# A graph layer with an expert layer on one core: order of VectorE's work in the edge stage, layout of TensorE's sums, gather bounds in a register, the starts of the edge and expert stages

## What was changed

- In the edge stage DVE makes all one-hots of an item straight after the products of the item before and ahead of by_attributes; at least one flush stands ahead of second, the others behind third.
- PE's sums write each operand's 256 columns in a row; ACT's scaling in update (L1288) reads the sums through a view that puts them in the old order.
- The bound of the indices is kept in a register that is set once, in three places (L856, L1197, L1621).
- The clear of the first blocks' semaphores and the barrier (L1880, L1881) go; POOL clears those semaphores after its last gather of the edge stage.
- The four clears of `el` go from POOL to DVE, ahead of its half of the accumulators; SP waits for the first of them ahead of item 0, for the second ahead of item 1, and so on.
- The Silu on one column goes to the end of ACT's nodes block, ahead of its wait for `onto`.
- At update's end SP waits for the scatters and loads the three lists first; the weights of blocks 0 and 1 come behind. The experts' numbers are read from memory ahead of that wait.
- `loaded` is split into `first_in` (constants and w1) and `second_in` (w2); PE's first layer, ACT's shift and the split of w1 wait for the first alone.

The diff, cut to its core:

```diff
+def kept_in_register(eng, name, value):
+    reg = eng.alloc_register(name)
+    eng.reg_mov(reg, value)
+    return reg
...
             in_phases(act, body)
+            a.activation(warm[:, :], K.eps[:, :], ACT.Silu)
             act.wait_ge(onto, 1)
...
-            sp.wait_ge(c["padded"], 4)
             def body(n, k, of):
                 ph = of(0)
+                if isinstance(n, int) and n < 4:
+                    sp.wait_ge(c["padded"], n + 1)
...
-            item_steps(sp, 0, NI, body)
+            item_steps(sp, 0, NI, body, 4)
...
-            for k in range(4):
-                nc.gpsimd.memset(el[k][:, :].bitcast(f32), 0.0).then_inc(c["padded"], 1)
+            last_row = kept_in_register(pool, "last_row", N_PAD - 1)
...
-                        bounds_check=N_PAD - 1, oob_is_err=False).then_inc(gathered[k], 16)
+                        bounds_check=last_row, oob_is_err=False).then_inc(gathered[k], 16)
             item_steps(pool, 0, NI, body)
+            nc.clear_and_free_semaphores(K.settled)
...
-            nc.scalar.activation(warm[:, :], K.eps[:, :], ACT.Silu)
             silu(0, 0)
...
+            for k in range(4):
+                v.memset(el[k][:, :].bitcast(f32), 0.0).then_inc(c["padded"], 1)
             v.memset(acc[:, 0:(NB + 1) // 2, :], 0.0).then_inc(c["cleared"], 1)
...
                     products(n - 1, (k - 1) % 4)
+                for j in range(of(0).pieces):
+                    one_hot(n, k, of(0), j)
                 by_attributes(n, k)
-                hots = [j for j in range(of(0).pieces)]
...
-                at_end = len(earlier) if newer else len(earlier) - 1
-                one_hot(n, k, of(0), hots[0])
-                for f in flushes[:max(at_end, 0)]:
+                at_end = max(len(earlier) if newer else len(earlier) - 1, 1)
+                for f in flushes[:at_end]:
                     flush(*f)
                 second(n)
-                for j in hots[1:]:
-                    one_hot(n, k, of(0), j)
                 third(n, k)
-                for f in flushes[max(at_end, 0):]:
+                for f in flushes[at_end:]:
                     flush(*f)
...
-                    into = ps_s[ph.bank(k, h)][:, :].rearrange("p (g o u) -> p g o u", g=4, o=2)
+                    into = ps_s[ph.bank(k, h)]
...
-                            x = t.matmul(into[:, :, o, :], rows_hot[:, j, :], msg[k % 2][:, j, o * D:(o + 1) * D],
+                            x = t.matmul(into[:, o * D:(o + 1) * D], rows_hot[:, j, :], msg[k % 2][:, j, o * D:(o + 1) * D],
...
-            load_weights(sp, A, K, 0, 0)
+            expert_of = [block_expert(sp, K, n) for n in range(2)]
...
             for n in range(3):
                 load_rows(sp, K, rows_at[n], n, True)
-            load_weights(sp, A, K, 1, 1)
+            for n in range(2):
+                load_weights(sp, A, K, expert_of[n], n)
...
-                a.activation(mid[k][:, :], acc[:, n, :], ACT.Identity, scale=K.sc_o[:, n:n + 1]).then_inc(c["mid"], 1)
+                a.activation(mid[k][:, :].rearrange("p (g o u) -> p g o u", g=4, o=2),
+                             acc[:, n, :].rearrange("p (o g u) -> p g o u", g=4, o=2), ACT.Identity,
+                             scale=K.sc_o[:, n:n + 1]).then_inc(c["mid"], 1)
...
-    sp.dma_start(K.ec[k][:, :], one(A["e_const"])).then_inc(K.loaded[k % 2], 16)
-    sp.dma_start(K.w1[k % 2][:, :, :].rearrange("p c n -> p (c n)"), one(A["w1"])).then_inc(K.loaded[k % 2], 16)
-    sp.dma_start(K.w2[k % 2][:, :, :].rearrange("p c n -> p (c n)"), one(A["w2"])).then_inc(K.loaded[k % 2], 16)
+    sp.dma_start(K.ec[k][:, :], one(A["e_const"])).then_inc(K.first_in[k % 2], 16)
+    sp.dma_start(K.w1[k % 2][:, :, :].rearrange("p c n -> p (c n)"), one(A["w1"])).then_inc(K.first_in[k % 2], 16)
+    sp.dma_start(K.w2[k % 2][:, :, :].rearrange("p c n -> p (c n)"), one(A["w2"])).then_inc(K.second_in[k % 2], 16)
...
-                    pe.wait_ge(loaded[k % 2], per(n, k % 2, 48))
+                    pe.wait_ge(first_in[k % 2], per(n, k % 2, 32))
...
+                    if j == 0:
+                        pe.wait_ge(second_in[k % 2], per(n, k % 2, 16))
                     pe.wait_ge(c["gelu"], n * NJ + (j + 1))
...
-        nc.clear_and_free_semaphores(nc.allocated_since(unused))
-        nc.all_engine_barrier()
+        K.settled = nc.allocated_since(unused)
```

More of the change, by code:

```diff
@@ L412, in nodes @@
         w_loT, w_proj, b_rows = m.sb("w_loT", [P, 4, P]), m.sb("w_proj", [P, 2, D]), m.sb("b_rows", [P, 2, P])
+        warm = m.sb("warm", [P, 1])
         onto_in, onto = (m.sem(z) for z in ("onto_in", "onto"))
@@ L1185, in _ @@
             pool.wait_ge(c["pads_out"], 16)
+            last_slot = kept_in_register(pool, "last_slot", NROW - 1)
             def powers(b):
@@ L1197, in scatter @@
                     g.indirect_dma_start(out=K.slots_d, out_offset=bass.IndirectOffsetOnAxis(ap=where_i[:, z:z + 1], axis=0),
-                                         in_=rows[:, i, FIRSTS[b] + j, :], in_offset=None, bounds_check=NROW - 1,
+                                         in_=rows[:, i, FIRSTS[b] + j, :], in_offset=None, bounds_check=last_slot,
                                          oob_is_err=True).then_inc(scattered, 16)
@@ L1529, in expert_weights, with block_expert, load_weights @@
     K.rec = [m.sb(f"rows{k}", [P, 4, 2], i32) for k in range(4)]
-def load_weights(sp, A, K, n, k):
-    e = sp.value_load(K.block_expert[0:1, bass.ds(n, 1)], min_val=0, max_val=E - 1)
+def block_expert(sp, K, n):
+    return sp.value_load(K.block_expert[0:1, bass.ds(n, 1)], min_val=0, max_val=E - 1)
+def load_weights(sp, A, K, e, k):
     one = lambda a: a[bass.ds(e, 1), :, :].rearrange("a p n -> (a p) n")
-    sp.dma_start(K.ec[k][:, :], one(A["e_const"])).then_inc(K.loaded[k % 2], 16)
-    sp.dma_start(K.w1[k % 2][:, :, :].rearrange("p c n -> p (c n)"), one(A["w1"])).then_inc(K.loaded[k % 2], 16)
-    sp.dma_start(K.w2[k % 2][:, :, :].rearrange("p c n -> p (c n)"), one(A["w2"])).then_inc(K.loaded[k % 2], 16)
+    sp.dma_start(K.ec[k][:, :], one(A["e_const"])).then_inc(K.first_in[k % 2], 16)
+    sp.dma_start(K.w1[k % 2][:, :, :].rearrange("p c n -> p (c n)"), one(A["w1"])).then_inc(K.first_in[k % 2], 16)
+    sp.dma_start(K.w2[k % 2][:, :, :].rearrange("p c n -> p (c n)"), one(A["w2"])).then_inc(K.second_in[k % 2], 16)
 def is_duo(n):
@@ L1571, in experts @@
         four = lambda name, shape, dt=f32: [m.sb(f"{name}{k}", shape, dt) for k in range(4)]
-        w1, w2, ec, loaded = K.w1, K.w2, K.ec, K.loaded
+        w1, w2, ec, first_in, second_in = K.w1, K.w2, K.ec, K.first_in, K.second_in
         w1_hi, w1_lo = two("w1_hi", [P, 2, H], f32r), two("w1_lo", [P, 2, H], f32r)
@@ L1598, in body @@
                     wait_apart(sp, c["sp_passed"], (c["used"], (n - 1) * NJ))
-                load_weights(sp, A, K, n, k)
+                load_weights(sp, A, K, block_expert(sp, K, n), k)
                 if not (static(n) and n + 1 >= NBK):
@@ L1609, in _ @@
             at = lambda i: bass.IndirectOffsetOnAxis(ap=i, axis=0)
-            bounds = dict(bounds_check=N_PAD + NPAD * P - 1)
+            bounds = dict(bounds_check=kept_in_register(pool, "last_token", N_PAD + NPAD * P - 1))
             def gather(n, k, duo, duo_before):
@@ L1733, in split @@
             def split(n, k, z):
-                act.wait_ge(loaded[k % 2], per(n, k % 2, 48))
+                if z < 2:
+                    act.wait_ge(first_in[k % 2], per(n, k % 2, 32))
+                else:
+                    act.wait_ge(second_in[k % 2], per(n, k % 2, 16))
                 if old(n, 2):
@@ L1879, in program @@
             nodes(nc, A, K)
-        nc.clear_and_free_semaphores(nc.allocated_since(unused))
-        nc.all_engine_barrier()
+        K.settled = nc.allocated_since(unused)
         weights = Mem(nc, ctx, "weights")
-        K.loaded = [weights.sem(f"loaded{k}") for k in range(2)]
+        K.first_in, K.second_in = ([weights.sem(f"{z}_in{k}") for k in range(2)] for z in ("first", "second"))
         K.rec_in = [weights.sem(f"rows_in{k}") for k in range(4)]
```

## The computation

```python
h = silu(edge_length_embedded @ W_mlp1 / sqrt(N_BASIS))
wa, wb, wc, wd = split(h @ W_mlp2 / sqrt(N_HID))          # 4 x 64 weights of an edge
g0, g1 = f0[edge_src], f1[edge_src]                       # 64 and 64 x 3 features of the source
m0a = wa * g0 * y0                                        # y0, y1: four attributes of an edge
m0b = wb * einsum('eum,em->eu', g1, y1) / sqrt(3)
m1a = wc * g0 * y1
m1b = wd * g1 * y0
s_mid, v_mid = segment_sum([m0a, m0b], edge_dst), segment_sum([m1a, m1b], edge_dst)
```

## The kernel as it stood

| what | us |
|---|---|
| median of 3 runs (3503.93, 3518.02, 3509.94) | 3509.94 |
| the profiled execution | 3522.68 |
| its span in the trace | 3520.6 |
| busy: PE / DVE / ACT / POOL | 3342.5 / 2677.8 / 2634.0 / 2371.9 |
| gathers of the edge stage, POOL L856, 1612 | 1774.5 |
| sums of the edge stage, PE L1016, 2 x 3224 records | 981.9 + 960.3 |

### Its profile

The page is one execution under the profiler, slowest core; times in us unless marked ns, Lnnn a source line. Parts: engine busy times, 40 slices in busy tenths (PEclk is TensorE's granted clock), DMA queues, the critical chain, the costliest instruction groups (busy, mean ns, idle before and its releaser), DMA issues. The chain is left out here.

```text
span 3520.6 us, 67353 instructions
## 1 busy us (share of the span) xinstructions
PE 3342.5 (95%) x15915; PEld 2816.3 (80%) x15915; DVE 2677.8 (76%) x5054; ACT 2634.0 (75%) x8258; POOL 2371.9 (67%) x2144
## 2 busy tenths in 40 slices
PE   5998999999999999999999999999889499999998
PEld 4886888888888888888888888888678478888887
DVE  7867888888888888888888888899867555665531
ACT  6768888888888888888888888888655276666642
POOL 5747777777777777777777777777626545544533
PEclk8998999999999999999999999999999699999999
DMA  6963333333333333333333333344348644555444
GB/s 225 302 218 95 106 106 107 106 106 106 105 107 106 106 106 105 107 106 106 106 106 106 105 107 106 107 109 112 84 106 146 129 137 124 134 139 142 118 125 129
DMA packets 322226, 431.91 MB, mean 123 GB/s; under 512 B 129227, under 2 KB 249751, under 8 KB 313943
## 3 DMA queue, kind: packets, MB, share of 16 engines
q0 software_dynamic: 105936, 253.72, 27.3%
q1 hardware_dynamic: 216199, 177.13, 17.7%
HBM read 366.03 MB, written 64.59 MB: 122 GB/s over the span
## 5 line engine op out<-in xcount | busy, mean ns | idle before, releaser
L856 POOL DMA_INDIRECT k_x<-gather_table,edges_edge x1612 | 1774.5, 1101 | 516.7 <-issue 422.4
L875 ACT ACTIVATE k_x<-k_x,edges_edge 128x64 f32<-128x64 f32 x4836 | 1198.6, 334 | 89.3 <-DVE k_x L948 88.9
L1016 PE MATMUL edges_ps_sum<-k_x,edges_hot_y 128*128 128x256 f32 x3224 | 981.9, 386 | 36.6 <-issue 16.6
L1016 PE MATMUL edges_ps_sum<-k_x 128*128 128x256 f32 x3224 | 960.3, 380 | 0.0
L1003 PE MATMUL edges_ps_edge<-k_w_e,edges_hT 100*128 100x256 f32 x3224 | 767.2, 381 | 17.1 <-ACT edges_hT L867 17.1
L1016 PEld LDWEIGHTS edges_ps_sum<-k_x,edges_hot_y 128*128 128x128 f32 x3224 | 586.5, 190 | 225.2 <-issue 138.8
L885 ACT ACTIVATE edges_hot_y<-k_x,edges_edge 128x128 f32<-128x128 f32 x1612 | 520.0, 390 | 295.1 <-DVE k_x L923 294.8
L1003 PEld LDWEIGHTS edges_ps_edge<-k_w_e,edges_hT 100*128 100x128 f32 x3224 | 613.1, 191 | 107.4 <-issue 18.2
L1016 PEld LDWEIGHTS edges_ps_sum<-k_x 128*128 128x128 f32 x3224 | 613.6, 190 | 83.1
L932 DVE TENSOR_TENSOR k_w_kvT<-k_x,edges_edge 128x768 f32<-128x768 f32 x403 | 386.6, 959 | 304.8 <-DMA k_x<-gather_table,edges_edge 304.5
L951 DVE TENSOR_TENSOR k_x<-k_x,edges_ps_edge 128x768 f32<-128x768 f32 x403 | 382.8, 950 | 0.0
(11 more groups left out here) (329 smaller groups left out, 4381.4 us busy)
## 6 DMA issues: line engine op xcount, KB each, us to landing
k_x<-in_w SPq DMA_DIRECT2D x64, 1024.0 KB, 7.0
k_x<-gather_table,edges_edge POOLq DMA_INDIRECT x1612
el_parts<-nodes_el_parts SPq DMA_DIRECT2D x41, 384.0 KB, 3.5
edges_el<-el_parts SPq DMA_DIRECT2D x355, 40.0 KB
edges_el<-el_parts SPq DMA_DIRECT2D x425, 20.0 KB
nodes_el<-in_el SPq DMA_DIRECT2D x41, 192.0 KB, 3.7
k_x<-in_x SPq DMA_DIRECT2D x7, 896.0 KB, 11.6
residual<-nodes_res SPq DMA_DIRECT2D x49, 128.0 KB, 4.0
```

Of the source, the lines that this page charges most:

```text
L856: nc.gpsimd.indirect_dma_start(out=rows[k][:, j, :], out_offset=None, in_=K.table_d.rearrange("t p d -> (t p) d"), in_offset=bass.Indirect ...
L875: x = nc.scalar.activation(g[:, j, D + MUL * (i + 1):D + MUL * (i + 2)], g[:, j, 2 * D:MSG], ACT.Identity, scale=y[k][:, j, 1 + i:2 + i])
L1016: x = t.matmul(into[:, :, o, :], rows_hot[:, j, :], msg[k % 2][:, j, o * D:(o + 1) * D], start=j % ph.len == 0 and o == 0, stop=(j + 1) % ...
```

## Timing with the edit

Run time went down by 2.3%.

The changed kernel takes 3426.85 us (median of 4 executions, 3423.07 to 3432.39) against 3508.36 us before, a ratio of 0.9765 with a 95% interval of 0.9739 to 0.9792. The forecast was 3422 us with a range of 3404 to 3480. The kernel before varies more than the changed one, from 3431.55 to 3527.83 us over all executions of this study; why is told with the experiments.

The account below looks back on a forecast made before the run. It took POOL's gathers, one of four held by a one_hot, to bound the quads; -79 - 2.3 - 4.5 - 2.4 = -88 us against the median 3509.94 gave 3422 us, range 3404 to 3480.

Parts of the forecast that it names:

- The bound and the order: Edge stage quads: POOL's gather held by one_hot sets 5.643 us an item; new order gives PE's 5.42, -79 us.
- none is held: Edge stage quads: in the new order no gather starts inside a one_hot, so POOL needs 5.24 us an item.
- The first: Edge stage: a mean hold of 0.30 us stays, POOL takes 5.54 us an item, 3464 us in all; 13%.
- The second: Edge stage: another operation holds the long gather, so the order does nothing for POOL; 3501 us, 8%.
- The third: Edge stage: one_hot catches the gather at L-1.55 (L: by_attributes' start) every item, period 5.78 us; 3550 us, 9%.
- Rivals 4 and 5: Edge stage: shorter sums leave POOL's 5.24 as bound, 3358 us, 4%; DVE waits for a gather in by_attributes, 3550, 2%.
- Start of the edge stage: Before the first product: dropping the barrier lets ACT's clear start up to 2.34 us earlier; -2.3 us.
- they fit, if its block begins earlier: Edge stage start: POOL's four clears, 1.92 us, fit into DVE's 7.48 us of idle time ahead of its half.
- Start of the experts: From last scatter to first tokens: lists loaded ahead of the weights come 5 to 7 us sooner; -4.5 us.
- Solos: Solo expert blocks: PE's first layer starts on w1 before w2 is in, 8 x 0.30 = -2.4 us.

Follow-up runs that it names:

- the flush alone: The kernel before with the flush moved ahead of second and the one_hot left behind by_attributes: 3553.18 us, one execution.
- the repeat: The changed kernel run again with nothing changed, beside a version with other starts: 3424.29 us, six executions.

## Looking back

### Why the prediction was right, and where its steps were off

- **The bound and the order.** POOL's held gather was the pace of the quads, and the new order gave PE's 5.42. -79 forecast, and -2.3 for the stage's start; the whole edge stage gave -80.5. The positions were the weak part: "none is held" is not so. VectorE's idle time was put ahead of by_attributes, and it came behind it, ahead of the flush (0.46 us in the item shown). So one_hot lies 0.66 us ahead of by_attributes and not 1.31, and second and third come later, where a gather starts that was placed in the products. One gather an item is held about 0.14 us by third, within the 0.18 us that POOL had to spare, so that the bound did not move. The margin was forecast; that the hold would fit into it was luck.
- **The rivals.** The first (part of the hold stays) is what happened in kind, too small to show. The second fell: the long gather is the one_hot's, since taking its second tensor away frees it. The third, a hold that locks in, did not come for the new order: without a head start it still came to 5.42. A lock of that kind is what the old order has, by another place of one_hot than the rival's: 5.62 us once a gather is caught, and 5.71 with the flush alone. Rivals 4 and 5 fell: sums are 379 ns long and start 0.216 us apart in both layouts, and by_attributes is 0.95 to 0.96 us with a gather running beside it.
- **What the prediction did not see.** It read 5.643 as the one pace of the old order. That order has a second one, PE's, which a head start reaches and a slip ends. The pace that it took as given was one state of the loop.
- **Start of the edge stage: -2.3 forecast, +0.6 measured** (first product 286.13, now 286.73). Two steps failed. The barrier was priced at all of ACT's 2.34 us of waiting; ACT still waits 1.39 us there, so that it gave 0.95. With the table load out of its way too, ACT's chain did come sooner by what was forecast: PE's weights start at 279.94 instead of 282.33. But the product then waits for VectorE. The step "they fit, if its block begins earlier" took DVE's 7.48 us ahead of its clear as idle, and the clear is longer than its row. At the pace of the four `el` clears, 2.10 us for 4 x 512 columns, its 12,800 columns are estimated at 13.1 us. From the end of the last `el` clear (268.72 + 2.10 = 270.82) to the first one_hot at 284.20 it is 13.4 us, and before, from the barrier's end near 269.2 to L932 at 282.92, 13.7. Before, VectorE's side was ready only 0.79 us ahead of PE's weights; now 2.1 us of clears stand ahead of its own, and it comes last. The first gather and the first hidden layer did come 1.9 to 2.0 us sooner (272.97 instead of 274.9), and VectorE's first by_attributes 2.0 later (284.94): together they make POOL's head start 11.2 us instead of 7.2, which no step foresaw.
- **Start of the experts: -4.5 forecast, -3.0 between these two profiles.** The lists were loaded 3.54 us behind the last scatter instead of 10.41, as costed. But from the lists to the first gather it is now 6.61 us, before 4.9 (2807.70 - 2802.78): part was given back. What is late next is not the weights, as the prediction allowed, but POOL: in all six profiles with the new loads its part of the block ends 9.10 or 9.11 us behind its last scatter, and the first gather stands at 10.14 or 10.15, whether SP's part ended at 6.7 us or at 9.1. What POOL does in that time its rows don't show. And 10.41 is the longest of seven profiles with the old loads (6.7 to 10.4): from the last scatter to the first tokens these took 21.5 us on the mean, the six new ones 20.3, so that some 1.2 us is the better figure for this gain.
- **Solos: -2.4 forecast, -1.8 between these two profiles** from the first tokens to the end (on the mean -1.4: 704.6 us in seven profiles of the old code, 703.2 in five of the new one). The gaps of 0.15 to 0.69 us ahead of five solo blocks are gone, 1.8 us in all; a wait of 2.32 us for tokens at 3360.46 is new, and in the repeat it was 1.43.
- **The sum.** -88 forecast, 81.5 between the medians. The stages that were priced gave 85.3 us between the two profiles (80.5 + 3.0 + 1.8). What is left is less than what the update stage alone varies by from one profile to the next, so that the nearness of the sum says less than the edge stage does.

### What to carry to other kernels

Where a GpSimd gather runs beside VectorE, look for gathers that are longer than the median and at which operation they start; if it reads two tensors in SBUF, move it to where no gather starts, or give it one tensor and scalars (one execution here). A loop of engines that wait for each other can have two stable paces: look at stretches of it in more than one profile, and ask of a change not only which pace it gives but whether the loop can leave that pace. Idle time ahead of a long clear is to be checked against what starts behind the clear before it is counted as free.

### What the runs showed of the hardware

- A gather that starts within a VectorE operation with two SBUF tensors is held to about its end: in the kernel before by 0.39 us on the mean and up to 0.53 under one_hot, and once by 0.82 under by_attributes. A gather that already runs does not slow such an operation: 397 of the 403 by_attributes there start beside one and take 0.96 us at the median, and the one with no gather near it took 0.95.
- The same order of instructions ran at 5.43 and at 5.62 us an item in one execution, with nothing changed but which operation a gather met.
- VectorE's clear of 12,800 columns took some 13.4 us by what stands around it, though its row says 10.72 us behind 2.62 us of idle time.
